# Cross-attention with a quantised feed-forward layer: loads issued in another order, GpSimd steps moved and joined, first-layer tiles rounded in pairs

### What is the reference?

```python
y = layernorm(x)                                   # over the 256 features
# 16 query heads of 16 features; 4 groups of heads share keys and values
scores = einsum('bghsd,bgtd->bghst', q, k) / sqrt(16)   # k = v = context
o = einsum('bghst,bgtd->bghsd', softmax(scores), v)
x = x + o @ Wc.T + bc
z = layernorm(x)
zq = clip(round(z / s1), -8, 7) * s1               # 4 bits, signed
W1q, W2q = round(W / sw) * sw, sw = max|W| / 7     # one scale for each matrix
h = zq @ W1q.T + b1q                               # 1024 hidden features
hq = clip(round(relu(h) / s2), 0, 15) * s2         # 4 bits, unsigned
out = x + hq @ W2q.T + b2q
```

### What does the change do?

- Loads: the bias row BC and the later parts of x, keys and values are issued behind the rows of maxima of batches 0 to 5; the second weight matrix and the small inputs are issued in later periods of ScalarE's list. Two of the four transfers with the maxima of batch 0 are issued by ScalarE.
- GpSimd: x plus the bias row is formed four batches at a time in periods 1 to 4, into X1 instead of X. The second layer norm folds the input scale into the variance (the square of the scale is made once on VectorE) and has one step less. Both bias vectors are rounded in one pass of 9 steps instead of two passes of 7 and 6 (not shown below), and the correction row takes 5 steps instead of 6 (not shown). The sums of the first layer norm of batches 14 and 15 move from period 5 to 9, and the squares to other periods.
- Weights: three parts are searched in periods 1 and 2 and two in period 3; three are scaled in periods 5 and 6 and two in period 7. The column sums and the total move from period 10 to 9 (not shown).
- First layer: VectorE rounds two tiles with one instruction (except for the last four tiles), and the tiles 1, 3, 6 and 14 go to the PSUM banks P_AT and P_QT instead of P_H.
- VectorE: the maximum over the rows of the weights' maxima moves up in period 4, and results come ahead of the additions in a period.
- The order of maxima and exponentials in TensorE's list is the same in both kernels.

```diff
--- before.py
+++ after.py
@@ -156,25 +155,29 @@
         one_zeroed, ones_ready, b2_zeroed, amx_zeroed = (sem(n) for n in ("one_zeroed", "ones_ready", "b2_zeroed", "amx_zeroed"))
         sent = [sem("sent0"), sem("sent1")]
-        RMX, SW, SS, RSS, CH, RSA = 2, 4, 6, 8, 10, 11
+        RMX, SW, SS, RSS, CH, RSA, S1SQ = 2, 4, 6, 8, 10, 11, 13
         TURN = {8: 0, 12: 1}
         HID = {p: ([], []) for p in range(NB)}
-        HID.update({8: ([], [0, 1]), 9: ([2], [3, 4]), 10: ([5], [6, 7]), 12: ([], [8]),
-                    13: ([9], [10]), 14: ([11], [12]), 15: ([13], [14, 15])})
+        HID.update({8: ([], [0, 1]), 9: ([2, 3], [4]), 10: ([5, 6], [7]), 12: ([], [8]),
+                    13: ([9], [10]), 14: ([11], [12]), 15: ([13, 14], [15])})
+
+        ASIDE = {1: P_AT, 3: P_QT, 6: P_QT, 14: P_QT}
         UNITS = {p: [p - 11] if 11 <= p <= 14 else [] for p in range(NB)}
-        SEARCH = {1: [(0, 0), (0, 1)], 2: [(0, 2), (0, 3), (1, 0)], 3: [(1, 1), (1, 2), (1, 3)]}
-        SCALE = {5: [(0, 0), (0, 1)], 6: [(0, 2), (0, 3)], 7: [(1, 0)], 8: [(1, 1)], 9: [(1, 2), (1, 3)]}
+        SEARCH = {1: [(0, 0), (0, 1), (0, 2)], 2: [(0, 3), (1, 0), (1, 1)], 3: [(1, 2), (1, 3)]}
+        SCALE = {5: [(0, 0), (0, 1), (0, 2)], 6: [(0, 3), (1, 0), (1, 1)], 7: [(1, 2), (1, 3)]}
         IDLES = {0: (0, 2), 1: (0, 3), 2: (2, 2), 3: (2, 1), 4: (2, 0)}
-
-
-        SUMS = {p: (2 * p + 4, 2 * p + 6) for p in range(6)}
+        BIAS = {6: range(0, 4), 7: range(4, 9)}
+        ADDS = {1: range(0, 4), 2: range(4, 8), 3: range(8, 12), 4: range(12, 16)}
+
+        SUMS = {0: (4, 6), 1: (6, 8), 2: (8, 10), 3: (10, 12), 4: (12, 14), 9: (14, 16)}
+        SQUARES = {1: (4, 6), 2: (6, 8), 3: (8, 10), 4: (10, 12), 7: (12, 14), 10: (14, 16)}
         turns_before = {p: sum(i in TURN for i in range(p)) for p in range(NB + 1)}
         units_before = {p: sum(len(UNITS[i]) for i in range(p)) for p in range(NB + 1)}
...
@@ -190,12 +193,17 @@
         def h_bank(i):
-            t = P_H if i <= 2 * NF or i % 2 == 0 else P_QT
+            if i <= 2 * NF:
+                t = ASIDE.get(i, P_H)
+            else:
+                t = P_H if i % 2 == 0 else P_QT
             return t[:, 0:size(i // NF) * S]
         def h_before(i):
-            return i - 1 if i <= 2 * NF else i - 2 if i > 2 * NF + 1 else -1
+            if i > 2 * NF + 1:
+                return i - 2
+            return max((j for j in range(i) if j not in ASIDE), default=-1) if i not in ASIDE and i != 2 * NF + 1 else -1
         def turn_bank(n):
             return as_bf16(P_QT) if n < 3 else P_S[:, 0, :].bitcast(bf16)
...
@@ -241,10 +249,16 @@
             def loads(p):
                 if p == 0:
+                    sp.dma_start(BC[:, :], bc.rearrange("(a n) -> a n", a=1).to_broadcast([S, D])).then_inc(bc_in, 16)
+                    load_x(4)
+                if p == 1:
+                    load_k(2)
                     load_x(5)
+                if p == 2:
+                    load_v(1)
+                if p == 3:
                     load_k(3)
-                    load_v(1)
-                if p == 1:
+                if p == 5:
                     load_v(2)
             load_x(0)
             load_k(0)
@@ -252,17 +266,15 @@
             load_x(2)
             load_k(1)
             load_x(3)
-            sp.dma_start(BC[:, :], bc.rearrange("(a n) -> a n", a=1).to_broadcast([S, D])).then_inc(bc_in, 16)
             load_v(0)
-            load_x(4)
-            load_k(2)
             def maxima(b):
                 r = b % RING
                 sp.wait_ge(nmt_done, b + 1)
-                for q in range(4):
+
+                for q in range(2 if b == 0 else 4):
                     sp.dma_start(QT[HD::32, r, :, 32 * q:32 * q + 32], NMT[32 * q:32 * q + G * HG, b % 2, :]).then_inc(nm_row[r], 16)
             def store(k):
...
             def rstd2(b):
+
                 pool.wait_ge(mv2_done, b + 1)
-                pool.tensor_scalar(VE2[:, b:b + 1], MV2[:, b, 1:2], EPS, 1.0, ALU.add, ALU.mult).then_inc(ve2_done, 1)
+                if b == 0:
+                    pool.wait_ge(square_ready, 1)
+                pool.tensor_scalar(VE2[:, b:b + 1], MV2[:, b, 1:2], EPS, SC[:, S1SQ:S1SQ + 1], ALU.add, ALU.mult).then_inc(ve2_done, 1)
+                pool.tensor_scalar(NM2[:, b:b + 1], MV2[:, b, 0:1], -1.0, 0.0, ALU.mult, ALU.add).then_inc(nm2_done, 1)
                 pool.wait_ge(ve2_done, b + 1)
-                pool.tensor_tensor(RS2[:, b:b + 1], VE2[:, b:b + 1], HALF[:, 0:1], ALU.pow).then_inc(rs2_done, 1)
-                pool.tensor_scalar(NM2[:, b:b + 1], MV2[:, b, 0:1], -1.0, 0.0, ALU.mult, ALU.add).then_inc(nm2_done, 1)
-                if b == 0:
-                    pool.wait_ge(scales, 1)
-                pool.wait_ge(rs2_done, b + 1)
-                pool.tensor_tensor(RQ2[:, b:b + 1], RS2[:, b:b + 1], SC[:, RSA:RSA + 1], ALU.mult).then_inc(rq2_done, 1)
+                pool.tensor_tensor(RQ2[:, b:b + 1], VE2[:, b:b + 1], HALF[:, 0:1], ALU.pow).then_inc(rq2_done, 1)
             def w_int(w, c):
                 pool.wait_ge(wm_done, NW * w + c + 1)
...
@@ -395,8 +408,8 @@
             pool.wait_ge(one_zeroed, 1)
             pool.memset(ONE[:, 0::32], 1.0).then_inc(ones_ready, 1)
             for p in range(NB + 4):
-                if p - 2 in SUMS:
-                    root1(*SUMS[p - 2], p + 1)
+                if p - 1 in SQUARES:
+                    root1(*SQUARES[p - 1], SQUARES[p - 1][0] // 2 + 1)
                 if p - 1 in SUMS:
                     mean1(*SUMS[p - 1])
                 if 3 <= p + 2 < NB:
@@ -405,17 +418,16 @@
                     rstd2(p - 4)
                     norm2(p - 4)
                     round2(p - 4)
-                if p == 1:
-                    pool.wait_ge(bc_in, 16)
-                if there(p - 1):
-                    pool.wait_ge(q_done, p)
-                    pool.tensor_tensor(X[:, p - 1, :], X[:, p - 1, :], BC[:, :], ALU.add).then_inc(xb_done, 1)
+                for b in ADDS.get(p, ()):
+                    if b == 0:
+                        pool.wait_ge(bc_in, 16)
+                    for c, (first, _) in enumerate(CX):
+                        if first == b:
+                            pool.wait_ge(x_in[c], 16)
+                    pool.tensor_tensor(X1[:, b, :], X[:, b, :], BC[:, :], ALU.add).then_inc(xb_done, 1)
                 for w, c in SCALE.get(p, ()):
                     w_int(w, c)
-                if p == 6:
-                    biases(0, range(7))
-                if p in (7, 8, 9):
-                    biases(1, (2 * (p - 7), 2 * (p - 7) + 1))
+                biases(BIAS.get(p, ()))
                 if p == 10:
                     correction()
...
@@ -514,12 +526,14 @@
                 vec.transpose(ONT[:, b % 2, :, :].rearrange("p j s -> p (j s)"),
                               ON[:, :, :, :].rearrange("p c h e -> p (c h e)")).then_inc(ont_done, 1)
-            def quantise(i):
-                n, f = divmod(i, NF)
-                place, at = half(n)
-                dve.wait_ge(relu_done, i + 1)
-                wait(dve, res_done, FIRST[min(n, 3) - 1] if n >= 2 else 0)
-                vec.tensor_scalar(HM[:, place, f, at], HF[:, i % 4, 0:size(n) * S], UMAX, HMAGIC, ALU.min, ALU.add).then_inc(hm_done, 1)
+            def quantise(i, n=2):
+
+                k, f = divmod(i, NF)
+                place, at = half(k)
+                dve.wait_ge(relu_done, i + n)
+                wait(dve, res_done, FIRST[min(k, 3) - 1] if k >= 2 else 0)
+                vec.tensor_scalar(HM[:, place, f:f + n, at], HF[:, i % 4:i % 4 + n, 0:size(k) * S], UMAX, HMAGIC,
+                                  ALU.min, ALU.add).then_inc(hm_done, n)
             def result(k):
                 dve.wait_ge(o_done, k + 1)
...
@@ -536,66 +550,62 @@
             norm1(1)
             vec.memset(NMAX[:, :, :], 0.0).then_inc(pads_ready, 1)
             stats1(2, 4)
-            late = []
+
+            FIRST_PAIR = {9: 0, 11: 6}
+            LAST_PAIR = {9: 2, 10: 4, 13: 8, 14: 10, 15: 12}
             for p in range(NB):
-                for i in late:
-                    quantise(i)
+                if p in FIRST_PAIR:
+                    quantise(FIRST_PAIR[p])
                 row_max(p, 0)
                 if p == 5:
                     scales_of_weights()
                 if there(p - 3):
                     divide(p - 3)
+                if p == 4:
+                    max_over_rows()
                 row_max(p, 1)
                 turn_max(p)
-                if p == 4:
-                    max_over_rows()
+                for k in UNITS[p]:
+                    result(k)
                 if there(p - 3):
                     add_x(p - 3)
                     aggr2(p - 3)
-                for i in HID[p][0]:
-                    quantise(i)
-                for k in UNITS[p]:
-                    result(k)
+                if p in LAST_PAIR:
+                    quantise(LAST_PAIR[p])
```

(115 more changed lines are left out.)

### What does the profiler show before the change?

One profiled execution on the slowest core, in us unless ns is written; L12 is line 12 of the kernel. 1 busy time (PEld: TensorE's weight loads), 2 busy tenths in 40 slices (PEclk: granted clock), 3 DMA queues, 4 the chain that ended last, 5 costly groups with the idle time before them and its releaser, 6 DMA issues.

```text
span 156.8 us, 3525 instructions
## 1 busy us (share of the span) xinstructions
PE 129.6 (83%) x1188; PEld 80.6 (51%) x1188; DVE 118.6 (76%) x250; ACT 89.5 (57%) x151; POOL 86.1 (55%) x210
## 2 busy tenths in 40 slices
PE   7995498977868893797889789998877999889992
PEld 2573173735545572444355747575632435458760
DVE  4589119999799996679797877989997467965752
ACT  3135148638396871968565336666654856357770
POOL 3454505185828988898984888627264433652000
PEclk9999569999999999999999999999999999999998
DMA  4999960000000000000000010101010000102211
GB/s 112 263 360 411 361 209 2 0 6 7 2 0 6 2 1 2 1 6 1 6 0 2 0 44 0 40 1 35 1 41 2 2 33 0 38 33 69 100 67 67
DMA packets 7927, 9.14 MB, mean 58 GB/s; under 512 B 3171, under 2 KB 5862, under 8 KB 7910
## 3 DMA queue, kind: packets, MB, share of 16 engines
q1 hardware_dynamic: 5600, 6.56, 12.8%
q10 hardware_dynamic: 2310, 2.37, 4.4%
HBM read 6.69 MB, written 2.10 MB: 56 GB/s over the span
## 4 chain that ended last, share of the span: by engine, by line
PE 48%; DVE 20%; ACT 9%; POOL 8%; issue 7%; DMA 3%; SPq 1%; DVEq 0%; POOLq 0%; ACTq 0%
DVE NMAX L481 8%; PE P_S L743 8%; PE P_PJ L802 6%; PE P_S L738 6%; PE P_H L830 6%; PE P_AT L840 4%; PE P_S L840 4%; ACT HF L645 4%; DMA QT<-NMT 3%; PE P_AT L789 3%; PE P_PJ L874 3%; DVE AMX L451 2%; PE P_QT L733 2%; PE P_QT L830 2%; DVE HM L522 2%
## 5 line engine op out<-in xcount | busy, mean ns | idle before, releaser
L481 DVE TENSOR_REDUCE NMAX<-P_S 128x8 f32<-128x1024 f32 x32 | 38.4, 1206 | 10.9 <-PE P_S L738 10.7
L610 ACT ACTIVATE PR<-P_S 128x1024 f32<-128x1024 f32 x32 | 32.7, 1022 | 24.2 <-PE P_S L743 24.2
L743 PE MATMUL P_S<-QT,KT 32*128 32x512 f32 x128 | 38.0, 668 | 7.9 <-DVE NMAX L481 3.9
L738 PE MATMUL P_S<-KT,QT 32*128 32x128 f32 x512 | 36.8, 287 | 0.5 <-ACT QT L615 0.5
L738 PEld LDWEIGHTS P_S<-KT,QT 32*128 32x128 f32 x512 | 31.3, 190 | 2.0 <-ACT QT L615 2.0
L645 ACT ACTIVATE HF<-P_H,B,SC 128x512 f32<-128x512 f32 (+1 forms) x28 | 20.0, 716 | 18.6 <-PE P_H L830 18.4
L522 DVE TENSOR_SCALAR HM<-HF 128x512 f32<-128x512 f32 (+1 forms) x40 | 16.5, 418 | 9.8 <-ACT HF L645 9.3
L743 PEld LDWEIGHTS P_S<-QT,KT 32*128 32x128 f32 x128 | 10.3, 191 | 21.6 <-issue 17.2
L802 PE MATMUL P_PJ<-WCT,ONT 128*128 128x256 f32 x64 | 17.3, 392 | 3.5 <-DVE ONT L514 3.4
L830 PE MATMUL P_H<-YT,W1T 128*128 128x512 bf16 (+1 forms) x56 | 15.0, 350 | 5.5 <-ACT HF L645 4.4
L789 PE MATMUL P_AT<-PR,V 128*32 128x512 f32 x128 | 17.1, 604 | 1.6 <-DVE X L526 1.5
(11 more groups left out here) (110 smaller groups left out, 212.7 us busy)
## 6 DMA issues: line engine op xcount, KB each, us to landing
out_x<-X SPq DMA_DIRECT2D x16, 128.0 KB, 1.8
X<-in_x SPq DMA_DIRECT2D x3, 512.0 KB, 6.9
W1R<-in_w1t ACTq DMA_DIRECT2D x2, 512.0 KB, 7.9
W2R<-in_w2t ACTq DMA_DIRECT2D x2, 512.0 KB, 7.7
QT<-NMT SPq DMA_DIRECT2D x64, 2.0 KB
V<-in_v SPq DMA_DIRECT2D x2, 256.0 KB, 7.1
KT<-in_kt SPq DMA_DIRECT2D x1, 512.0 KB, 7.8
V<-in_v SPq DMA_DIRECT2D x1, 512.0 KB, 6.5
```

The source lines that it names most:

```text
L481: vec.tensor_reduce(NMAX[:, b % 2, 2 * HG * j:2 * HG * (j + 1)].rearrange("p (g h) -> p g h", h=HG), P_S[:, 2 * j:2 * j + 2, :].rearrange( ...
L610: sc.activation(PR[:, b % 2, 2 * j:2 * j + 2, :], P_S[:, 2 * j:2 * j + 2, :], ACT.Exp).then_inc(pr_done, 1)
L738: return mm(P_S[:, g, hh * S:(hh + 1) * S], QT[rows, b % RING, hh, :], KT[rows, b, :], start=True, stop=True, tile_position=(32 * g, 0))
L743: return mm(P_S[:, g, :], KT[rows, b, :], QT[rows, b % RING, :, :].rearrange("p h s -> p (h s)"), start=True, stop=True, tile_position=(32 ...
```

### How fast was the old version?

| what | value |
|---|---|
| time, median of 3 runs (lowest, highest) | 159.73 us (158.37, 159.94) |
| the profiled execution's own time | 159.38 us |
| its span in the profile | 156.8 us |
| TensorE busy, share of the span | 129.6 us, 83% |
| VectorE | 118.6 us, 76% |
| ScalarE | 89.5 us, 57% |
| GpSimd | 86.1 us, 55% |
| busy from 40 to 60 us: TensorE, VectorE, ScalarE, GpSimd | 16.47, 18.53, 14.57, 14.76 us |
| busy from 60 to 80 us, the same | 15.07, 15.13, 13.20, 18.05 us |
| busy from 120 to 157 us, the same | 31.63, 22.17, 21.27, 11.30 us |
| granted TensorE clock, 15 to 30 us | 0.77 of full speed |

### Did it help?

The changed kernel takes 144.9 us (median of 4 runs, 143.06 to 145.85); the kernel before took 159.35 us beside it (median of 4 runs). The medians count every run; the ratio and its interval leave out the runs more than 1.5% above the fastest of their kernel, here those of 145.42 and 145.85 us, and by it the gain is 15.5 us. The profiled execution took 144.39 us, with a span of 142.5 us.

What follows compares the result with a forecast made beforehand. It took the kernel as bound early by a transfer, in the middle by GpSimd's and VectorE's lists together, at the end by TensorE. Gains of 4.0 + 2 + 1 = 7 us gave 152.7, predicted as 153 us, range 149 to 157.5.

Steps and rivals of the forecast that it cites:

- the loads: Early, batch 0's maxima: split issues and later bulk loads land the transfer at 13.7 us, about 4.0 us gained, all on the path.
- the separate banks shorten the wait between matmul and Relu in periods 9 and 10: an estimate of 1 us: First layer: separate banks shorten waits in periods 9 and 10, paired rounding saves VectorE fixed cost; together 1 us.
- the two steps that the diff made lighter: GpSimd's chain, 47 to 62 us: bias additions and scaling of the root leave its list; some 2 us come through.
- The last 37 us are TensorE's and hardly change: End of the kernel: TensorE holds the last 37 us, which hardly change; no gain counted.
- The strongest way to end slower: Late weight loads delay VectorE's weight maxima and later weight work, paired rounding starves output matmuls: 163 us; slower given 0.07.

### Why was the prediction wrong?

The direction was right, the size was not: 153 us was forecast, with 149 as the low end, and 144.9 us measured. The main cause of the gain is that four waits were taken out of the chain which runs through TensorE, none of them by making an instruction shorter. Put back one at a time in the changed kernel, with the rest as changed, they cost: the second PSUM bank for the first layer's tiles 4.1 us (149.02 us), the order and the queues of the loads 3.4 us (148.35 us), ScalarE's sums ahead of the scaled weights 3.3 us (148.22 us), the place of the results in VectorE's list 1.7 us (146.62 us). That is 12.5 of the 14.4 us by the medians; by the ratios it is 16.9 of 15.5 us. Each of these figures is uncertain by about 2 us, and parts undone one at a time need not add up. Paired rounding (145.32 us), GpSimd's two steps a period (144.46 us) and the schedule of the weights (144.72 us), put back alone, cost nothing that the times could tell.

Only the wait for the loads was priced near its size. The other three stand in the trace of the kernel before too, in its lists of waits (engine, line, releaser: us in total, times, longest). From 40 to 90 us:

```profile
PE P_H L830 <- ACT HF L645: 3.5, 3, 1.6
POOL W1T L371 <- ACT W1R L652: 2.9, 1, 2.9
PE P_QT L816 <- POOL YR L385: 2.4, 1, 2.4
```

From 81 to 122 us:

```profile
PE P_AT L789 <- DVE X L526: 1.5, 3, 0.6
```

Point by point:

- Held in the main: the loads. The prediction put 4.0 us on the path, by a landing at 13.7 us instead of a start at 17.70 us. The scores started at 14.63 us, 3.1 us earlier, and the lead at the next row maxima was 3.9 us; nothing later took it back. With the loads put back 3.4 us were lost. Part of the match is luck: TensorE's granted clock was 0.50 of full speed for 3 us in this trace and for 6 us in that of before, and between two traces with the same clock there the loads made 3.1 us.
- The step that failed most: "the separate banks shorten the wait between matmul and Relu in periods 9 and 10: an estimate of 1 us", pairs and banks together. The mechanism was right and the size was wrong: with a single bank TensorE waited four times, 3.8 us in all, and the kernel lost 4.1 us. TensorE was at 83% over the whole span of the kernel before, but in this stretch its list was a chain of matmul, Relu, matmul, scores, and each wait of about 0.96 us was paid in full. The trace of before had the number: TensorE waited 3.5 us for Relu, three times, from 40 to 90 us.
- The second step that failed: in the middle the prediction took from GpSimd's chain (47 to 62 us) the two steps that the diff made lighter, 2 us. With both put back alone the time did not change, and the trace lost 1.0 to 1.3 us. That chain did set the pace, and TensorE waited 2.4 us at its end, but another part of the diff freed it. In the trace before, the squares and sums of batches 12 to 15 stand on ScalarE ahead of the scaled weights (43.98 to 45.77 us), GpSimd waits 2.92 us for these, and two roots of 0.7 us each follow in its list before the row that the first turn waits for. Moving them to periods 7, 9 and 10 was in the diff and was not priced; put back alone it costs 3.3 us. What the two GpSimd steps would cost with the sums still in their old place was not run.
- Not priced either: the result ahead of the addition, 1.7 us. In the trace before, TensorE's attention waited 1.5 us in three waits for that result, which stood behind the addition, the statistics and a rounding on VectorE.
- "The last 37 us are TensorE's and hardly change" nearly held: of the lead, 1.3 us arose after the last row maxima (13.0 to 14.3 us).
- The strongest way to end slower, weights coming late and starved output matmuls, did not appear.
- Open: whether anything is left beside the four. By the medians about 2 us are left, by the ratios nothing is. One place is period 5, where the lead grows by 1.15 us; the maximum over the rows of the weights' maxima was moved up there, and TensorE no longer waits for it (0.7 us before). That was read from the traces and not tried alone. GpSimd's shorter rounding of the bias vectors was not put back either.

### What carries over to other kernels?

Where several engines work through fixed lists, price a change by the waits of the engine that carries the chain, each by its releaser, and look for every line of the diff that stands ahead of that releaser: here a 0.96 us wait for a PSUM bank and 1.9 us of sums that were needed only later, in front of a weight, were worth more than the steps taken out of the busiest helper. A second bank, a result written before an unrelated addition and small urgent transfers ahead of bulk loads cost no instruction. Undoing one part of the changed kernel at a time shows which parts it now depends on; it does not show what a part would cost with the others undone too, and a microsecond is lost in the noise unless the trace shows where it falls.

### What did the runs show of the hardware?

VectorE and GpSimd can delay each other. VectorE's 128x256 multiplication into ON takes 0.42 us in most periods, and 0.99 us where GpSimd started an addition 0.02 us ahead of it. The timelines of GpSimd and VectorE in the kernel before:

```profile
108.56 0.72 POOL L412 TENSOR_TENSOR X<-X,BC 128x256 f32<-128x256 f32 x1
```

```profile
108.58 0.99 DVE L508 TENSOR_TENSOR ON<-AS,RSUM 128x256 f32<-128x256 f32 x1
```

In the changed kernel both started at 96.47 us, and there the multiplication took its 0.42 us and GpSimd's rounding 0.68 us instead of 0.41. The Trainium skill, SBUF — State Buffer, SBUF: two separate sides, states that a VectorE instruction with two SBUF inputs and a GpSimd instruction that reads SBUF take turns at a shared pair of ports, the one that starts first for its whole length. The trace agrees in kind: 0.57 us longer beside an addition of 0.72 us. It is no main term here, since moving these additions back changed the time by nothing that could be told.

TensorE's granted clock early in the span differed from one execution to the next. It was 0.50, the lower of its two levels (1.2 against 2.4 GHz), from 16 to 19 us in the changed kernel's trace, from 16 to 22 us in the kernel before and from 17 to 23 us with the old order of loads put back; in these two TensorE had waited 3.8 and 3.7 us for the first maxima. But it was 0.50 from 16 to 22 us also in the run with the results put back behind the additions, whose early lists and waits are those of the changed kernel, and it stayed at 1.00 in three other runs. So the long wait is not shown to be the cause. What the clock costs: from the row maxima of batch 1 to those of batch 2 it took 6.2 to 6.3 us in the three runs at 1.00, and 7.2 to 7.5 us in the five others with the changed loads. A difference of about 1 us between two such executions therefore says nothing of the lists.
